# A new order of the work on all engines of a fused two-layer cross-attention kernel, with its stores in another order

**Profile.** One profiled execution on the slowest core, in us unless ns is written; L12 is line 12 of the kernel. 1 busy time (PEld: TensorE's weight loads), 2 busy tenths in 40 slices (PEclk: granted clock), 3 DMA queues, 4 the chain that ended last, 5 costly groups with the idle time before them and its releaser, 6 DMA issues.

```text
span 138.6 us, 4131 instructions; the slowest of 8 cores (137.4 to 138.6 us)
## 1 busy us (share of the span) xinstructions
PE 129.8 (94%) x1223; PEld 103.4 (75%) x1223; DVE 110.3 (80%) x301; ACT 87.3 (63%) x188; POOL 57.0 (41%) x77
## 2 busy tenths in 40 slices
PE   5899999999999999999999999999999999899930
PEld 5778999744446999746777758789899998877720
DVE  0389988999998998899899967939894868958560
ACT  3066988919946583603642495977059999988700
POOL 2201443005452249009202469582415126559830
PEclk9999999999999999999999999999999999999997
DMA  1799920000000000000000000000000000000005
GB/s 33 215 315 307 275 89 1 5 0 0 0 5 2 0 0 2 5 0 0 7 0 5 2 0 0 5 0 0 5 0 2 5 2 0 0 5 2 5 0 151
DMA packets 3382, 5.02 MB, mean 36 GB/s; under 512 B 413, under 2 KB 2210, under 8 KB 3362
## 3 DMA queue, kind: packets, MB, share of 16 engines
q1 hardware_dynamic: 3090, 4.50, 10.8%
q10 hardware_dynamic: 272, 0.26, 0.5%
HBM read 4.24 MB, written 0.52 MB: 34 GB/s over the span
## 4 chain that ended last, share of the span: by engine, by line
PE 83%; DVE 5%; issue 4%; DMA 2%; ACT 1%; POOL 1%; DVEq 1%; ACTq 0%; POOLq 0%
PE bank L656 15%; PE bank L689 10%; PE bank L669 10%; PE bank L637 6%; PE bank L679 5%; PE bank L638 5%; PE bank L641 5%; PE bank L710 5%; PE bank L719 4%; DMA xcs<-in_xc 2%; PE bank L745 2%; PE bank L587 1%; PE bank L728 1%; PE bank L836 1%; PE bank L806 1%
## 5 line engine op out<-in xcount | busy, mean ns | idle before, releaser
L971 ACT ACTIVATE vbuf<-bank 128x512 f32<-128x512 f32 x22 | 12.2, 612 | 13.4 <-PE bank L656 13.4
L637 PE MATMUL bank<-kn_hi,m_lo 128*128 128x256 f32 x64 | 18.9, 296 | 0.2 <-DVE m_lo L1122 0.2
L638 PE MATMUL bank<-kn_hi,m_hi 128*128 128x256 f32 x64 | 18.1, 282 | 0.0
L641 PE MATMUL bank<-kn_lo,m_hi 128*128 128x256 f32 x64 | 18.1, 282 | 0.0
L963 ACT ACTIVATE kbuf<-bank 128x512 f32<-128x512 f32 x20 | 11.7, 599 | 7.8 <-PE bank L641 7.6
L669 PE MATMUL bank<-kbuf,qn 128*64 128x512 f32 x64 | 16.2, 594 | 0.0
L689 PEld LDWEIGHTS bank<-vbuf,probT 128*64 128x64 f32 x256 | 14.2, 137 | 2.4 <-issue 2.1
L421 POOL TENSOR_TENSOR prob<-prob,b_mx 128x1024 f32<-128x1024 f32 x5 | 10.5, 2100 | 11.4 <-DVE b_mx L1242 11.4
L689 PE MATMUL bank<-vbuf,probT 128*64 128x128 f32 x256 | 15.1, 273 | 0.0
L1441 POOL TENSOR_TENSOR z_rs<-z_mv,neg_half 128x2 f32<-128x2 f32 x8 | 5.5, 699 | 17.4 <-DVE z_mv L1173 17.4
L656 PE MATMUL bank<-vfc_lo,vn_hi 128*64 128x512 f16 x64 | 12.7, 383 | 0.0
(11 more groups left out here) (171 smaller groups left out, 319.2 us busy)
## 6 DMA issues: line engine op xcount, KB each, us to landing
hid<-in_heads_vf SPq DMA_DIRECT2D x1, 1024.0 KB, 10.2
xcs<-in_xc SPq DMA_DIRECT2D x3, 256.0 KB, 10.4
hid<-in_heads_kq SPq DMA_DIRECT2D x1, 512.0 KB, 7.4
rows<-in_rows SPq DMA_DIRECT2D x1, 512.0 KB, 12.0
ffn<-in_ffn SPq DMA_DIRECT2D x1, 512.0 KB, 13.1
out<-hid SPq DMA_DIRECT2D x3, 128.0 KB, 2.2
xcs<-in_xc SPq DMA_DIRECT2D x2, 128.0 KB, 4.5
hid<-in_heads_kq ACTq DMA_DIRECT2D x1, 256.0 KB, 4.2
```

The costliest lines, as they stand in the source:

```text
L637: mm(dst, m_lo[:, hp, par, :], kn_hi[:, g, :], start=True, stop=False)
L638: mm(dst, m_hi[:, hp, par, :], kn_hi[:, g, :], start=False, stop=False)
L641: last = mm(dst, m_hi[:, hp, par, :], kn_lo[:, g, :], start=False, stop=True)
L971: activation(vbuf[:, s % VRING, n * HP // 2:(n + 1) * HP // 2, :], by_head(from_), ACT.Copy).then_inc(v_evac_act, 1)
```

**Old kernel.**

| | before |
|---|---|
| median time, us | 139.84 (139.6 to 140.05, 3 runs) |
| the profiled execution: its own time, us | 140.18 |
| the profiled execution: span of the slowest core, us | 138.6 (all cores 137.4 to 138.6) |
| TensorE matmul busy, us (share of the span) | 129.8 (94%) |
| TensorE weight load busy, us | 103.4 (75%) |
| VectorE busy, us | 110.3 (80%) |
| ScalarE busy, us | 87.3 (63%) |
| GpSimd busy, us | 57.0 (41%) |
| DMA | 5.02 MB, 36 GB/s on average |

**Task.**

```python
def _L0_xattn_ref(q, k, v, ...):          # q is x, k and v are both ctx_1024; 128 sequences of 64 tokens, D = 128
    qn = _ln(q, ln_q_g, ln_q_b)
    kn = _ln(k, ln_k_g, ln_k_b)
    vn = _ln(v, ln_v_g, ln_v_b)
    qh = jnp.einsum('btd,hed->bhte', qn, Wq)      # 16 heads of 64
    kh = jnp.einsum('btd,hed->bhte', kn, Wk)
    vh = jnp.einsum('btd,hed->bhte', vn, Wv)
    attn = jnp.einsum('bhte,bhse->bhts', qh, kh)
    attn = attn + rel_bias[idx]
    p = jax.nn.softmax(attn / scale, axis=-1)
    out = jnp.einsum('bhts,bhse->bhte', p, vh)
...
    attn_out = out @ fc_w.T + fc_b
    x = q + attn_out
    h = _ln(x, ln2_g, ln2_b)
    ff = jax.nn.gelu(h @ W1.T + b1, approximate=False) @ W2.T + b2
    return x + ff

def _L1_xattn_ref(input_features, query_feature, ...):   # ctx_1024 and the result of L0
    norm_X = _layernorm(input_features, norm1_w, norm1_b)
    norm_F_L = _layernorm(query_feature, norm2_w, norm2_b)
    attended = _attention(norm_F_L, norm_X, norm_X, scale)
    h = jax.nn.gelu(attended @ fc1_w.T + fc1_b, approximate=False)
    cross_attended = h @ fc2_w.T + fc2_b
    norm_cross = _layernorm(cross_attended, norm3_w, norm3_b)
    self_attended = _attention(norm_cross, norm_cross, norm_cross, scale)
    skip_connect = cross_attended + gamma1 * self_attended
    return norm_F_L + gamma2 * skip_connect
```

**Modification.** Stores are issued in the order 0, 1, 2, 3, 4 in place of 1, 0, 2, 4, 3. All lists of calls of TensorE, ScalarE, VectorE and GpSimd are written in a new order, with new banks, and some copies out of PSUM go to the other engine (ScalarE copies 25 of the 32 key products where it had 20, and 23 of the 32 value products where it had 22). `finish` runs in the order 0, 1, 2, 3, 4 where it ran in the order 4, 3, 0, 2, 1. The functions called are the same. The diff, cut to the lists that the text speaks of:

```diff
@@ banks and who copies what out: each list of this kind is rewritten @@
-OUT_AT = [(0, 19), (5, 25), (3, 22), (1, 19), (6, 24)]
-KEYS_ON_DVE = [11, 13, 14, 16, 24, 27, 31, 25, 17, 18, 20, 28]
-VALUES_ON_DVE = [1, 5, 14, 11, 19, 18, 22, 30, 29, 28]
+OUT_AT = [(3, 20), (5, 21), (6, 27), (0, 23), (1, 22)]
+KEYS_ON_DVE = [3, 6, 20, 21, 16, 28, 27]
+VALUES_ON_DVE = [0, 8, 6, 2, 11, 7, 17, 26, 25]
...
@@ SyncE @@
-            store(1); store(0); store(2); store(4); store(3)
+            store(0); store(1); store(2); store(3); store(4)
@@ TensorE, its last instructions @@
-            cross_down(3, h4_out(2)); self_scores(1, cross_probs_out(3)); self_scores(0, h4_out(4))
-            keep_warm(3, CN_AT[2], c_out(0)); transpose_c(2, c_out(0)); keep_warm(1, CN_AT[4], h4_out(3))
-            transpose_c(4, h4_out(3)); transpose_c(3, c_out(1)); transpose_self(1, cross_out(2))
-            transpose_self(0, cross_out(4)); self_scores(3, cross_out(3)); self_scores(2, self_exps_out(1))
-            self_scores(4, self_exps_out(0)); keep_warm(1, OUT_AT[0], c_out(2)); self_attend(0, c_out(2))
-            transpose_self(3, c_out(3)); transpose_self(4, c_out(4)); transpose_self(2, self_probs_out(0))
-            self_attend(4, self_exps_out(3)); self_attend(3, self_probs_out(1)); self_attend(2, self_exps_out(4))
-            self_attend(1, self_exps_out(2))
+            cross_down(3, cross_probs_out(3)); cross_down(4, xf_out(3)); self_scores(0, cross_probs_out(4))
+            self_scores(1, c_out(0)); keep_warm(3, CN_AT[2], h4_out(3)); transpose_c(2, h4_out(3))
+            transpose_c(3, h4_out(4)); transpose_self(0, c_out(1)); self_scores(2, cross_out(2))
+            self_scores(3, cross_out(3)); transpose_c(4, cross_out(4)); self_attend(0, self_exps_out(0))
+            transpose_self(1, c_out(2)); transpose_self(2, c_out(3)); self_scores(4, self_probs_out(0))
+            self_attend(1, self_exps_out(1)); self_attend(2, self_exps_out(2)); transpose_self(3, c_out(4))
+            transpose_self(4, self_exps_out(3)); keep_warm(2, OUT_AT[3], self_probs_out(1))
+            self_attend(3, self_probs_out(1)); keep_warm(2, OUT_AT[4], self_probs_out(2))
+            self_attend(4, self_probs_out(2))
@@ ScalarE, its first and its last instructions @@
-            exp_table(); keys_in(0); m_high_part(0, 0); m_high_part(0, 1); context_in(0); m_high_part(1, 0)
-            m_high_part(1, 1); keys_out(0, 0); m_high_part(2, 0); m_high_part(2, 1); keys_out(0, 2); values_in(0)
...
-            c_in(1); cross_copy(2); cross_copy(4); exp_table(); cross_copy(3); exps_self(1); exps_self(0); c_in(2)
-            c_in(3); c_in(4); self_probs(0); exps_self(3); self_probs(1); exps_self(4); exps_self(2); self_probs(3)
-            self_probs(4); self_probs(2)
+            keys_in(0); m_high_part(0, 0); m_high_part(0, 1); context_in(0); m_high_part(1, 0); keys_out(0, 0)
+            m_high_part(1, 1); m_high_part(2, 0); m_high_part(2, 1); xf_copy(0); values_in(0); keys_in(1)
...
+            cross_probs(4); c_in(0); cross_gelu(3); cross_gelu(4); c_in(1); cross_copy(2); exp_table()
+            cross_copy(3); cross_copy(4); exps_self(0); c_in(2); c_in(3); self_probs(0); exps_self(1); exps_self(2)
+            c_in(4); exps_self(3); self_probs(1); self_probs(2); exps_self(4); self_probs(3); self_probs(4)
@@ VectorE, its first and its last instructions @@
-            ctx_statistics(0); ctx_aggregate(0); normalise_ctx(dve, 0); bound_values(); first_keys_in()
-            m_low_part(0, 0); kn_low_half(0); m_low_part(0, 1); x_statistics(0); m_low_part(1, 1); clear(xf)
-            x_aggregate(0); m_low_part(1, 0); ctx_statistics(1); x_statistics(1); xf_copy(0); ctx_aggregate(1)
-            x_aggregate(1); m_low_part(2, 0); m_low_part(2, 1); normalise_ctx(dve, 1); normalise_x(dve, 1)
...
-            normalise_c(dve, 4); max_self(0); normalise_c(dve, 3); invert_self(1); invert_self(0); max_self(3)
-            f_shift(dve, 4); max_self(4); max_self(2); invert_self(3); invert_self(4); invert_self(2); finish(4)
-            finish(3); finish(0); finish(2); finish(1)
+            clear(xf); ctx_statistics(0); ctx_aggregate(0); normalise_ctx(dve, 0); bound_values(); first_keys_in()
+            kn_low_half(0); m_low_part(0, 0); m_low_part(0, 1); m_low_part(1, 0); x_statistics(0); ctx_statistics(1)
+            ctx_aggregate(1); x_statistics(1); m_low_part(1, 1); m_low_part(2, 0); normalise_ctx(dve, 1)
+            m_low_part(2, 1); keys_out(0, 3); x_aggregate(0); ctx_statistics(2); ctx_aggregate(2); kn_low_half(1)
...
+            normalise_c(dve, 2); max_self(0); f_shift(dve, 4); max_self(1); normalise_c(dve, 3); normalise_c(dve, 4)
+            invert_self(0); max_self(2); max_self(3); invert_self(1); finish(0); max_self(4); invert_self(2)
+            finish(1); invert_self(3); finish(2); finish(3); invert_self(4); finish(4)
@@ GpSimd, its last instructions @@
-            cross_gain(pool, 3); gather_out(pool, 0); gather_out(pool, 3); c_gain(pool, 4); c_gain(pool, 3)
-            gather_out(pool, 4); c_gain(pool, 1); c_gain(pool, 2); gather_out(pool, 2); gather_out(pool, 1)
+            c_gain(pool, 3); c_gain(pool, 2); cross_gain(pool, 2); cross_gain(pool, 3); gather_out(pool, 2)
+            gather_out(pool, 3); cross_gain(pool, 4); c_gain(pool, 4); gather_out(pool, 4)
```

More of the change, by code:

```diff
@@ L71 @@
[L71 to L86, removed]
@@ L87 @@
[L87 to L92 removed]
+W_AT = [((1, 2), (5, 2)), ((7, 1), (0, 1))]
+WIDTH_AT = (6, 3)
+KEYS_AT = [(5, 0), (2, 1), (3, 1), (5, 1), (6, 1), (6, 4), (4, 4), (3, 2), (4, 2), (3, 3), (2, 4), (6, 2), (4, 3),
+           (3, 4), (4, 5), (2, 2), (4, 7), (2, 7), (5, 7), (5, 6), (7, 7), (6, 10), (7, 9), (0, 5), (6, 11), (6, 12),
+           (6, 15), (5, 9), (2, 9), (4, 11), (3, 8), (6, 14)]
@@ new lines @@
+SCORES_AT = [(5, 3), (0, 2), (7, 2), (5, 4), (1, 4), (6, 8), (2, 6), (1, 6), (6, 13), (1, 8), (0, 7), (2, 11),
+             (1, 10), (7, 13), (7, 15), (0, 11)]
+PROBS_AT = [(0, 4), (7, 8), (1, 7), (2, 8), (2, 10), (7, 12), (7, 11), (1, 9), (5, 10), (5, 11), (5, 12), (0, 12),
+            (7, 19), (6, 19), (7, 20), (4, 18)]
+VALUES_AT = [(3, 5), (0, 3), (7, 6), (1, 5), (3, 6), (7, 3), (6, 7), (4, 8), (6, 6), (3, 7), (6, 9), (5, 5), (7, 4),
+             (2, 5), (7, 5), (5, 8), (0, 8), (1, 11), (7, 18), (4, 15), (7, 14), (6, 16), (4, 14), (3, 9), (2, 12),
+             (3, 11), (1, 12), (1, 13), (5, 14), (6, 17), (5, 13), (0, 10)]
@@ new lines @@
+ATTEND_AT = [(7, 10), (4, 9), (4, 13), (4, 12), (3, 12), (0, 13), (3, 13), (2, 14)]
+HT_AT = [(0, 9), (7, 16), (2, 13), (6, 21), (0, 16)]
+DOWN_AT = [(1, 14), (0, 14), (1, 16), (4, 20), (3, 16)]
+FT_AT = [(3, 14), (6, 20), (6, 23), (7, 23), (0, 18)]
+CROSS_AT = [(7, 21), (5, 15), (5, 18), (4, 21), (3, 17)]
+CPT_AT = [(6, 22), (2, 15), (0, 19), (4, 22), (3, 18)]
+H4_AT = [(5, 17), (2, 16), (2, 18), (0, 20), (1, 19)]
+CD_AT = [(2, 17), (1, 18), (6, 25), (4, 23), (7, 25)]
+CN_AT = [(5, 19), (2, 19), (0, 21), (1, 20), (7, 26)]
@@ L93 @@
+SELF_AT = [(3, 19), (5, 20), (6, 26), (4, 24), (2, 21)]
+SPT_AT = [(2, 20), (0, 22), (1, 21), (7, 27), (4, 25)]
+OUT_AT = [(3, 20), (5, 21), (6, 27), (0, 23), (1, 22)]
+UP_AT = [(4, 16), (6, 18), (7, 17), (4, 17), (1, 15), (0, 15), (5, 16), (7, 22), (1, 17), (0, 17)]
+XKC_AT = [(3, 15)]
+CBIAS_AT = [(4, 19)]
 CROSS_ON_ACT = [3]
 M_BEGINS = [q * HP // 2 + first for q, first, _ in M_PARTS]
-KEYS_ON_ACT = [0, 2, 3, 4, 1, 5, 8, 15, 6, 12, 7, 10, 9, 22, 26, 29, 23, 19, 30, 21]
-KEYS_ON_DVE = [11, 13, 14, 16, 24, 27, 31, 25, 17, 18, 20, 28]
@@ L104 @@
+VALUES_ON_DVE = [0, 8, 6, 2, 11, 7, 17, 26, 25]
+PROBS_ON_ACT = [0, 1, 2, 6, 4, 7, 8, 9, 10, 11, 12, 14]
+PROBS_ON_DVE = [3, 5, 13, 15]
+ATTENDED = [0, 1, 3, 2, 5, 4, 6, 7]
 UNIT_OF = [u for u, (_, n) in enumerate(UNITS) for _ in range(n)]
@@ L846, in _ @@
[L846 to L870, removed]
@@ new lines, in _ @@
+            transpose_x(0, k_out(15)); keys(0, 6, k_out(12)); keys(0, 5, width_out()); keys(1, 5, k_out(9))
+            keys(1, 2, x_out(0)); transpose_ctx(2, k_out(5)); keys(1, 6, k_out(6)); scores(0, 0, w_out(0, 1))
+            scores(0, 1, w_out(1, 1)); scores(1, 0, w_out(1, 0)); scores(1, 1, s_out(0))
+            transpose_ctx(3, k_out(14)); transpose_x(1, w_out(0, 0)); values(0, k_out(13)); values(1, s_out(1))
+            values(5, s_out(2)); values(8, ctx_out(2)); scores(2, 0, x_out(1)); values(13, k_out(10))
@@ new lines, in _ @@
+            values(11, s_out(3)); values(4, v_out(0)); values(6, v_out(8)); values(3, s_out(4))
+            values(12, v_out(5)); scores(3, 0, v_out(13)); scores(3, 1, v_out(3)); scores(2, 1, v_out(6))
+            values(14, v_out(12)); values(9, v_out(4)); values(10, s_out(5)); values(2, v_out(14))
+            transpose_probs(0, 0, v_out(1)); keys(2, 0, ctx_out(3)); keys(2, 4, v_out(2)); keys(2, 5, v_out(10))
+            keys(2, 7, p_out(0)); keys(2, 1, s_out(6)); transpose_probs(0, 1, k_out(20)); keys(2, 3, v_out(11))
@@ new lines, in _ @@
```

(61 more changed lines are left out.)

142 lines of the change are left out of this document (44 added, 98 removed).

**Effect.** Change in run time: -0.74%.

| | before | after |
|---|---|---|
| median time, us | 139.83 (12 executions) | 138.85 (12 executions, 138.32 to 140.49) |
| ratio | | 0.9926, 95% interval 0.9900 to 0.9952 |
| span of the cores in the profiled execution, us | 137.4 to 138.6 | 136.5 to 137.1 on seven cores, 138.8 on core 6 |

The kernel is 1.0 us faster, where 2.0 us had been forecast. The ratio and its interval leave out the slow executions: two of after (140.42 and 140.49 us) and one of before (158.81 us).

What follows compares the result with a forecast made beforehand. TensorE was taken to bound the kernel behind its first microseconds, with a chain of short steps at the end. The terms 2.1 - 0.3 + 0.2 = 2.0 us off gave 139.84 - 2.0 = 137.8 us, range 136.6 to 139.5 us.

Steps and rivals of the forecast that it cites:

- The stores: Kernel's end: last store begins 0.1 to 0.7 us after the last finish, not 2.4 us; 2.1 us off.
- The dense stretch: Behind the first microseconds, up to the end chain: TensorE always busy, same matmuls in another order; 0 us change.
- The last chain: Kernel's end: units 0 to 2 run ahead of unit 4's scores, then a single tile's chain; net loss 0.3 us.
- The start: Kernel's beginning: clearing xf (0.54 us) moves under the first load, other VectorE steps move too; 0.2 us off.
- The strongest way to the other side: Start or chains of units 2 to 4: new TensorE waits of 2.6 us, time 140.4 us; chance of slower 0.10.

**Why the prediction was right in its direction and twice too large.**

**The stores: right, 2.1 us forecast, 2.7 us measured.** Before, SyncE took unit 1 first, which VectorE finished last, so all five stores were issued behind the last finish. I forecast that the last store would begin 0.1 to 0.7 us behind the last finish in place of 2.4 us. It begins 0.07 us behind it in place of 2.74 us, as the last two finishes are now 1.0 us apart and a store takes 0.6 us to issue, and from the last finish to the end of the span it takes 1.99 us in place of 4.66 us. This is the main cause of the measured gain. Two runs show it from either side: with the one store line changed in the kernel before, to the order of its own finishes, the kernel took 138.13 us, 1.8 us less than before and no more than the whole change; with the last unit stored first in the kernel after, so that all stores wait again, it took 142.23 us, 2.3 us more than before, and 4.8 us from the last finish to the end. The store line alone is not the cause either: put back to its old text in the new kernel it costs 0.4 us at the end (2.43 us from the last finish to the end of the span in place of 1.99 us), since the finishes now run in the order 0 to 4. That kernel took 140.42 us, but the clock had fallen on four of its cores, so its time doesn't show the price of the line. It is the fit of the two orders that counts.

**The dense stretch: wrong; this is the step that failed.** The prediction put "0 us" for everything up to the last chain, as the same matmuls come in another order. From the first product of weights to the first self scores the new lists take 118.22 us where the old ones took 117.15 us, 1.1 us more for the same number of matmuls of each kind. Of this, 0.4 us are waits: on core 0 TensorE stands still for 1.26 us in place of 0.89 us. A new one of 0.36 us stands before the first scores at 25.8 us; against it, the waits in the last 8 us of the stretch fell from 0.6 us to between 0.25 and 0.4 us. The other 0.7 us lie inside the busy time, 116.91 us where it was 116.19 us, in which short waits can hide, as the records of matmuls overlap. No run isolates most of this. One part is shown: the new list moved ScalarE's first table load from its head, where ScalarE waits for data, to 27.09 us, where it takes 1.28 us of an engine that is busy for 5.97 of the 6.00 us from 25 to 31 us. With the load put back at the head this stretch took 0.34 us less, of which 0.26 us lie before one product whose operand ScalarE now wrote earlier; the profile had shown only 0.14 us of that as idle time. The Trainium skill, page "ScalarE: Activation LUTs", section "What ACT_TABLE_LOAD costs", gives about 1283 ns for the load itself, and the trace agrees (1.28 us). I had read the busy row of TensorE as "no idle time to give", which was true, and taken from it that nothing could be lost but by a new wait. I had not asked what the new order costs inside the busy time, nor what each of the other engines, which the change packs anew, would give back.

**The last chain: right in sign, mis-sized, 0.3 us forecast, 0.8 us measured.** From the first self scores to the last finish it takes 10.01 us in place of 9.24 us. Two cores of the kernel after took 9.55 us, 0.3 us over before, which is the forecast size; this part holds the new order of the units and two more idle matmuls of TensorE, and no run takes them apart. The other five took 10.0 to 10.1 us, and the difference is VectorE held up beside GpSimd (0.45 us). First a core of the slower kind (core 0), GpSimd and VectorE:

```profile
126.33 0.46 POOL L488 TENSOR_TENSOR hid<-hid,rows 128x128 f32<-128x128 f32 x1
126.45 0.48 DVE L488 TENSOR_TENSOR hid<-hid,rows 128x128 f32<-128x128 f32 x1
126.74 0.78 POOL L505 TENSOR_TENSOR hid<-hid 128x256 f32<-128x256 f32 x1
...
127.06 1.23 DVE L431 TENSOR_SCALAR normed<-hid,d_mv,d_rs 128x128 f32<-128x128 f32 x2
127.47 1.86 POOL L494 TENSOR_TENSOR normed<-normed,rows 128x256 f32<-128x256 f32 x3
```

and then one of the faster kind (core 1), VectorE alone:

```profile
126.94 0.28 DVE L488 TENSOR_TENSOR hid<-hid,rows 128x128 f32<-128x128 f32 x1
...
127.34 1.00 DVE L431 TENSOR_SCALAR normed<-hid,d_mv,d_rs 128x128 f32<-128x128 f32 x2
```

The two kinds differ in which engine begins its shift of the second layer's input (f_shift, L488) first. Where GpSimd's came first, that of VectorE took 0.48 us in place of 0.28 us, and the first of the two normalisations (L431) 0.54 us in place of 0.34 us, so TensorE waited 1.0 us for it in place of 0.6 us. With two GpSimd operations cut to 2 columns the pair of normalisations took 0.59 us in place of 1.23 us, and the stage 0.2 us less (9.8 us); the f_shift of VectorE still took 0.48 us there. So 0.2 us of the 0.45 us between the two kinds are shown by a change of the kernel; the rest is read from the rows, where the f_shift alone takes 0.2 us longer. With that f_shift moved behind the normalisations TensorE's wait fell to 0.4 us, but the stage by 0.1 us alone. With the last unit stored first all eight cores were of the faster kind and took 9.54 to 9.63 us; what sets the kind is open. The Trainium skill, page "SBUF — State Buffer", section "SBUF: two separate sides", says that VectorE and GpSimd share a pair of ports under an exclusive lock: of a GpSimd operation and a VectorE operation in a two-port mode or with two inputs in SBUF, the one that starts first has the pair for its whole instruction. For these operations the trace agrees: the first normalisation, of 0.54 us from 127.06 us, ends at 127.60 us, within 0.1 us of the GpSimd operation that began before it (126.74 + 0.78 = 127.52 us). For GpSimd's operations of one element for each partition it does not (see the last paragraph of this document).

**The start: half right.** The clearing of xf left the chain, as forecast, and the first product of weights comes 0.2 us earlier. But the same product comes between 6.3 and 7.4 us on the cores of both kernels, with the arrival of the loads, so this 0.2 us cannot be told from chance: with the lists of before and only its store line changed, the median was 6.44 us, 0.35 us earlier than in before itself. Nothing is gained behind it.

**The strongest way to the other side** was new waits of TensorE at the start or in the chains of the last units, of 2.6 us more than forecast. It came about in part: 1.6 us more than forecast (1.9 us against 0.3 us). The stores, 0.6 us better than forecast, made good for some of it.

**What to carry to other kernels.**

Read the order of the stores against the order in which their inputs are finished, and let the smallest piece be finished and stored last: here one such line in the old kernel was worth 1.8 us of 139.9 us, while the new lists cost 1.9 us, and the end of the span came 1.9 us behind the issue of a last store with one tile and 2.6 us behind one with two. When a change mixes one plain repair with a new order of everything, run the repair alone, since the rest may cost more than it brings. And where TensorE is busy for all of a stretch, a new order can still make it longer, and the idle time in the profile shows only a part of that (0.4 of 1.1 us here): compare the time between two points that both kernels have, and look for table loads in busy places, and for elementwise work of GpSimd beside work of VectorE that the chain hangs on.

**What the runs showed that was not expected.**

**The clock of single cores falls inside the last chain.** The granted clock of core 6 and core 0 of the kernel after, each from 128 to 131 us and from 131 to 134 us (the clock is the first figure behind the busy times of the five engines):

```profile
128.00:131.00 3.00, 2.26 (x28) 1.77 (x30) 2.46 (x9) 2.33 (x9) 3.00 (x6) 0.84 0.00 0
131.00:134.00 3.00, 3.00 (x44) 2.77 (x42) 1.38 (x6) 1.32 (x5) 2.74 (x6) 0.59 0.15 45
```

```profile
128.00:131.00 3.00, 2.86 (x53) 2.39 (x54) 2.25 (x11) 2.61 (x10) 3.00 (x6) 1.00 0.00 0
131.00:134.00 3.00, 3.00 (x40) 2.47 (x38) 2.53 (x12) 0.66 (x3) 1.77 (x5) 1.00 0.26 71
```

Core 6 has part of this stretch at the lower of the clock's two levels, 1.2 GHz in place of 2.4 GHz, and from its first self scores to its last finish it took 11.3 us, where core 0 took 134.66 - 124.58 = 10.1 us. So the fall costs 1.2 us, and 1.2 to 1.4 us on the other cores that show it in the runs; I had expected 2.0 us, but 0.9 us of core 6's longer span comes from its later start (7.44 us against 6.58 us). As the time is that of the slowest core, one core is enough: 4 of the 12 executions of after have a core at a mean clock of 0.988 and took 139.8 to 140.5 us, the other eight have a median of 138.6 us. No core of before, and none with only its store line changed, shows the fall ahead of its last matmul in the profiled execution. What TensorE did ahead of it differs: from 125 to 130 us on core 0 it was busy for 4.72 us in the kernel before and 3.93 us in the kernel after. With TensorE's wait for the normalisation of unit 3 filled by eight idle matmuls (4.91 us busy; 139.82 us, as they take 1.85 us in a gap of 1.0 us), and with this wait shortened to 0.4 us by moving VectorE's f_shift behind the normalisations (138.99 us), no core showed it in ten executions. The cores point the same way. In the profiled executions of after and of the three kernels that keep its lists around this place (old store line, last unit stored first, table load moved), TensorE waited 1.0 us for the normalisation of unit 3 on 19 of 32 cores and 0.6 us on 13; the clock fell on 8 of the 19 and on none of the 13. That a less busy TensorE brings the fall is borne out by this, and is not shown beyond doubt: of the cores with the long wait six were in after and six in the kernel with the old store line, and the clock fell on one and on four of them. No run explains that, nor why only some of these cores fall. With the two GpSimd operations cut short TensorE still waited 0.76 us, and four of eight cores had the fall.

**Short GpSimd operations did not hold up VectorE.** Two deviations of GpSimd (L1442, one element for each partition) took 1.07 us in all from 125.29 us on core 0 of the kernel after. Beside them VectorE ran two normalisations from 125.70 us in 0.62 us together, about what the pair takes alone (0.59 us). They are the same instruction that GpSimd's longer operations held up, so by the exclusive lock of the Trainium skill, page "SBUF — State Buffer", section "SBUF: two separate sides", they should have waited for GpSimd. The measurement decides, and it shows no such wait.
